# Seven layers of attention on eight cores: five step orders instead of two, the MLP's normed rows on VectorE, V's product last in its group

## The edit

Every engine's loop gets five orders: for the phases from `UNITS` on, for those with the first MLP product of the post-normed layer, for the other MLP phases, for those with the QKV products of a self layer, and for the rest. On TensorE only the MLP phases below `UNITS` get another order than before. Cut to the core:

```diff
 # TensorE, MLP phases below UNITS (both kinds alike)
     scores(j); turn_attention(j + OUT); mlp_down(j + MLP_OUT)
-    if exists(j - 1):
-        transposes(j - 1, 1)
     if turns_of(j):
         turns(j)
+    if exists(j - 1):
+        transposes(j - 1, 1)
     project(j + OUT); mlp_up(j + MLP_UP); values(j + VALUES); transposes(j, 0); qkv(j + QKV)

 # ScalarE, MLP phases below UNITS
     copy_attention(j + OUT)
-    exps(j - 1, 1)
     copy_turned(j)
+    exps(j - 1, 1)
     gelus(j + MLP_UP)
 # ... then, post-normed MLP: exps(j, 0), copy_rows(j + QKV) as before; the other MLP phases:
-    exps(j, 0)
     copy_rows(j + QKV)
+    exps(j, 0)

 # VectorE
+def mlp_norm_end(n):
+    normalised(n, mlp_norm, mlp_norm.normed[:, n % RING, :]).then_inc(mlp_h_ready.sem, 1)
 # called last in every phase whose out_n is in MLP_PRE_NORM (in phases of self QKV before rope)
 # post-normed MLP phases and the other MLP phases:
     maximum(j, 0)
-    maximum(j, 1)
     mlp_post_norm_begin(mlp_n)
+    maximum(j, 1)
 # self QKV phases: attention_post_norm_end before rope (no unit has both)
 # phases from UNITS on
+    mlp_residual(mlp_n); normalise(j + VALUES); residual(out_n); mlp_norm_begin(out_n); mlp_norm_end(out_n)
-    mlp_residual(mlp_n); residual(out_n); mlp_norm_begin(out_n); normalise(j + VALUES)

 # GpSimd
-def mlp_norm_end(n):
-    b = n % RING
-    inverse_root(n, mlp_norm)
-    pool.wait_ge(mlp_norm.root.sem, mlp_norm.root.at(n))
-    pool.tensor_scalar(mlp_norm.normed[:, b, :], x[:, stream_of(n), :], mlp_norm.mean_var[:, b, 0:1],
-                       mlp_norm.rstd[:, b:b + 1], ALU.subtract, ALU.mult).then_inc(mlp_h_ready.sem, 1)
 # MLP phases below UNITS: pre root, expand, then
-    mlp_norm_end(out_n); inverse_root(mlp_n, mlp_post_norm)
-    attention_bias(j); mlp_post_norm_end(mlp_n); inverse_root(out_n, post_norm); mlp_bias(out_n)
+    inverse_root(out_n, mlp_norm); inverse_root(mlp_n, mlp_post_norm)
+    mlp_post_norm_end(mlp_n); inverse_root(out_n, post_norm); attention_bias(j); mlp_bias(out_n)
 # phases from UNITS on
+    mlp_bias(out_n); inverse_root(out_n, mlp_norm)
 # self QKV phases
+    mlp_bias, expand, root of post_norm, pre_norm, mlp_post_norm, mlp_norm, attention_bias, mlp_post_norm_end
 # all others
+    expand, root of post_norm, pre_norm, mlp_bias, root of mlp_norm, mlp_post_norm_end,
+    attention_bias, root of mlp_post_norm

 # TensorE, qkv(n)
     if layer in SELF:
         matmul(ps_wide[:, K_COLS], ...)
-        the four matmuls of V
-    ins = matmul(ps_wide[:, Q_COLS], ...)
+    ins = matmul(ps_wide[:, Q_COLS], ...)
+    if layer in SELF:
+        the four matmuls of V, ins = the last
     ...
     ins.then_inc(qkv_ready.sem, 1)
```

More of the change, by code:

```diff
@@ L518, in _ @@
                     mlp_n, out_n, pre = j + MLP_OUT, j + OUT, j + STATS
-                    if has_mlp(j + MLP_UP):
+                    if j >= UNITS:
+                        if has_mlp(out_n):
+                            mlp_bias(out_n)
+                        if exists(out_n) and layer_of(out_n) in MLP_PRE_NORM:
+                            inverse_root(out_n, mlp_norm)
+                    elif has_mlp(j + MLP_UP) and layer_of(j + MLP_UP) in MLP_POST_NORM:
                         if has_pre_norm(pre):
@@ L524, in _ @@
                         if exists(out_n) and layer_of(out_n) in MLP_PRE_NORM:
-                            mlp_norm_end(out_n)
+                            inverse_root(out_n, mlp_norm)
                         if exists(mlp_n) and layer_of(mlp_n) in MLP_POST_NORM:
                             inverse_root(mlp_n, mlp_post_norm)
+                        if exists(mlp_n) and layer_of(mlp_n) in MLP_POST_NORM:
+                            mlp_post_norm_end(mlp_n)
+                        if exists(out_n) and layer_of(out_n) in POST_NORM:
+                            inverse_root(out_n, post_norm)
@@ new lines, in _ @@
+                        if exists(j):
+                            attention_bias(j)
+                        if has_mlp(out_n):
+                            mlp_bias(out_n)
+                    elif has_mlp(j + MLP_UP):
+                        if has_pre_norm(pre):
+                            inverse_root(pre, pre_norm)
+                        if exists(j + EXPAND):
+                            expand(j + EXPAND)
+                        if exists(out_n) and layer_of(out_n) in MLP_PRE_NORM:
+                            inverse_root(out_n, mlp_norm)
+                        if exists(mlp_n) and layer_of(mlp_n) in MLP_POST_NORM:
+                            inverse_root(mlp_n, mlp_post_norm)
+                        if exists(mlp_n) and layer_of(mlp_n) in MLP_POST_NORM:
+                            mlp_post_norm_end(mlp_n)
+                        if exists(out_n) and layer_of(out_n) in POST_NORM:
+                            inverse_root(out_n, post_norm)
+                        if exists(j):
+                            attention_bias(j)
+                        if has_mlp(out_n):
+                            mlp_bias(out_n)
+                    elif exists(j + QKV) and layer_of(j + QKV) in SELF:
+                        if has_mlp(out_n):
+                            mlp_bias(out_n)
+                        if exists(j + EXPAND):
+                            expand(j + EXPAND)
+                        if exists(out_n) and layer_of(out_n) in POST_NORM:
+                            inverse_root(out_n, post_norm)
+                        if has_pre_norm(pre):
+                            inverse_root(pre, pre_norm)
+                        if exists(mlp_n) and layer_of(mlp_n) in MLP_POST_NORM:
+                            inverse_root(mlp_n, mlp_post_norm)
+                        if exists(out_n) and layer_of(out_n) in MLP_PRE_NORM:
+                            inverse_root(out_n, mlp_norm)
@@ L531, in _ @@
                             mlp_post_norm_end(mlp_n)
[L532 to L535, removed]
                     else:
@@ L538, in _ @@
                             expand(j + EXPAND)
+                        if exists(out_n) and layer_of(out_n) in POST_NORM:
+                            inverse_root(out_n, post_norm)
                         if has_pre_norm(pre):
                             inverse_root(pre, pre_norm)
-                        if exists(out_n) and layer_of(out_n) in POST_NORM:
-                            inverse_root(out_n, post_norm)
+                        if has_mlp(out_n):
+                            mlp_bias(out_n)
+                        if exists(out_n) and layer_of(out_n) in MLP_PRE_NORM:
+                            inverse_root(out_n, mlp_norm)
+                        if exists(mlp_n) and layer_of(mlp_n) in MLP_POST_NORM:
+                            mlp_post_norm_end(mlp_n)
                         if exists(j):
@@ L546, in _ @@
                             inverse_root(mlp_n, mlp_post_norm)
[L547 to L552, removed]
                     if j == STREAMS:
@@ L659, in _ @@
                 for j in PHASES:
-                    if has_mlp(j + MLP_UP):
+                    if j >= UNITS:
+                        if exists(j + OUT):
+                            copy_attention(j + OUT)
+                        if exists(j - 1):
+                            exps(j - 1, 1)
+                        if turns_of(j):
+                            copy_turned(j)
+                        if has_mlp(j + MLP_UP):
+                            gelus(j + MLP_UP)
+                    elif has_mlp(j + MLP_UP) and layer_of(j + MLP_UP) in MLP_POST_NORM:
+                        if exists(j + OUT):
+                            copy_attention(j + OUT)
+                        for i in ctx_steps_of(j)[:-1]:
+                            if not ctx_roped(i):
+                                copy_ctx(i)
+                        if turns_of(j):
+                            copy_turned(j)
+                        if exists(j - 1):
+                            exps(j - 1, 1)
+                        gelus(j + MLP_UP)
+                        if exists(j):
+                            exps(j, 0)
+                        if exists(j + QKV) and not is_rope(j + QKV):
+                            copy_rows(j + QKV)
+                        for i in ctx_steps_of(j)[-1:]:
+                            if not ctx_roped(i):
+                                copy_ctx(i)
+                    elif has_mlp(j + MLP_UP):
+                        if exists(j + OUT):
+                            copy_attention(j + OUT)
+                        for i in ctx_steps_of(j)[:-1]:
+                            if not ctx_roped(i):
+                                copy_ctx(i)
+                        if turns_of(j):
+                            copy_turned(j)
+                        if exists(j - 1):
+                            exps(j - 1, 1)
+                        gelus(j + MLP_UP)
+                        if exists(j + QKV) and not is_rope(j + QKV):
+                            copy_rows(j + QKV)
```

(178 more changed lines are left out.)

## What the kernel has to compute

```python
# L0: pre-norm self attention, pre-norm cross attention, pre-norm MLP
x = x + attn(ln(x)) @ Wo;  x = x + attn(ln(x), ctx) @ Wo;  x = x + gelu(ln(x) @ W1 + b1) @ W2 + b2
# L1: rms-norm cross attention with rope, no MLP
x = x + attn(rope(rms(x) @ Wq), rope(ctx @ Wk), ctx @ Wv) @ Wo
# L2: post-norm: causal self attention, cross attention, MLP
x = ln(x + attn(x)); x = ln(x + attn(x, ctx)); x = ln(x + gelu(x @ W1 + b1) @ W2 + b2)
# L3: as L0, with biases and no causal mask
# attn: softmax(q @ k.T / sqrt(8)) @ v for each head; all float32; MLP hidden width 512
```

## Baseline

| | |
|---|---|
| time, median of 3 (lowest to highest) | 349.87 us (349.01 to 350.55) |
| time of the profiled execution | 349.13 us |
| its span on the slowest core, core 5 | 347.3 us |
| TensorE matmuls, busy share of the span | 87% |
| VectorE | 73% |
| ScalarE | 65% |
| GpSimd | 54% |
| TensorE's granted clock | 0.9 or more of full speed in 38 of 40 slices, 0.7 and 0.5 in the last two |

### Profiler output for the unedited kernel

How to read it: one execution, slowest core, us unless ns; L and a number is a source line. 1 busy time by engine, 2 the same in 40 slices (tenths; PEclk the granted TensorE clock), 3 DMA queues, 4 the chain that set the end, 5 groups by cost and what they waited for, 6 DMA issues and landing times.

```text
span 347.3 us, 16653 instructions; the slowest of 8 cores (341.5 to 347.3 us)
## 1 busy us (share of the span) xinstructions
PE 300.9 (87%) x7104; PEld 223.4 (64%) x7104; DVE 254.5 (73%) x693; ACT 227.4 (65%) x531; POOL 187.3 (54%) x363
## 2 busy tenths in 40 slices
PE   2699999898899898999998888999999999899865
PEld 1366656565677676666666656767776766676654
DVE  3457878856879989956788887878878899875420
ACT  2335545778898895455554448999996644798921
POOL 2658465525747664222344357888876554756340
PEclk9999999999999999999999999999999999999975
DMA  7531010320000000000000000000000000000000
GB/s 124 169 83 36 30 37 17 102 83 5 2 4 3 3 4 2 4 4 5 3 4 4 5 4 3 4 2 2 6 2 5 4 5 4 9 12 9 17 10 15
DMA packets 4824, 7.30 MB, mean 21 GB/s; under 512 B 1040, under 2 KB 3856, under 8 KB 4752
## 3 DMA queue, kind: packets, MB, share of 16 engines
q1 hardware_dynamic: 3888, 6.03, 6.4%
q10 hardware_dynamic: 864, 0.21, 0.3%
HBM read 5.72 MB, written 0.52 MB: 18 GB/s over the span
## 4 chain that ended last, share of the span: by engine, by line
PE 65%; DVE 13%; ACT 12%; issue 5%; DMA 1%; POOL 1%; DVEq 1%; SPq 0%; ACTq 0%; POOLq 0%
PE ps_scores_t L859 14%; PE ps_back L800 8%; PE ps_hidden L766 8%; PE ps_back L780 7%; PE ps_scores L730 6%; ACT probs L655 4%; PE ps_wide L822 4%; PE ps_hidden L872 4%; DVE shifted L1091 3%; PE ps_wide L820 3%; DVE row_max L1086 3%; PE ps_back L745 2%; PE ps_hidden L840 2%; PE ps_scores L716 2%; PE ps_hidden L849 2%
## 5 line engine op out<-in xcount | busy, mean ns | idle before, releaser
L655 ACT ACTIVATE probs<-ps_scores_t 128x512 f32<-128x512 f32 x112 | 66.9, 597 | 57.8 <-PE ps_scores_t L859 57.3
L1086 DVE TENSOR_REDUCE row_max<-ps_scores 128x8 f32<-128x512 f32 x112 | 71.5, 679 | 20.9 <-PE ps_scores L730 20.5
L1091 DVE TENSOR_TENSOR shifted<-ps_scores,row_max 128x512 f32<-128x512 f32 x112 | 76.6, 698 | 0.0
L859 PE MATMUL ps_scores_t<-ident,shifted 128*128 128x128 f32 x448 | 72.1, 284 | 3.9 <-DVE shifted L1091 3.1
L859 PEld LDWEIGHTS ps_scores_t<-ident,shifted 128*128 128x128 f32 x448 | 49.4, 142 | 9.3 <-DVE shifted L1091 4.1
L505 POOL TENSOR_TENSOR k_slots<-k_self,slot_mask 128x512 f32<-128x512 f32 x24 | 24.9, 1040 | 39.0 <-ACT k_self L613 32.9
L730 PE MATMUL ps_scores<-k_slots,q_rows 32*32 32x256 f32 x1792 | 42.2, 395 | 0.0
L766 PE MATMUL ps_hidden<-turned,w_mlp 128*128 128x128 f32 x192 | 29.4, 299 | 11.5 <-ACT turned L591 8.9
L766 PEld LDWEIGHTS ps_hidden<-turned,w_mlp 128*128 128x128 f32 x192 | 24.9, 203 | 16.0 <-ACT turned L591 10.5
L505 POOL TENSOR_TENSOR k_slots<-k_ctx,slot_mask 128x512 f32<-128x512 f32 x32 | 33.3, 1040 | 0.0
L465 POOL TENSOR_TENSOR x_bias<-x,rows 128x128 f32<-128x128 f32 x64 | 28.6, 455 | 5.5 <-DVE x L1119 5.5
(11 more groups left out here) (99 smaller groups left out, 560.1 us busy)
## 6 DMA issues: line engine op xcount, KB each, us to landing
w_mlp<-in_w_mlp SPq DMA_DIRECT2D x3, 512.0 KB, 3.4
rows<-in_rows SPq DMA_DIRECT2D x1, 960.0 KB, 5.7
w_qo<-in_w_qo SPq DMA_DIRECT2D x7, 128.0 KB, 2.1
ctx_t<-in_ctx SPq DMA_DIRECT2D x1, 512.0 KB, 9.4
w_ctx<-in_w_ctx SPq DMA_DIRECT2D x1, 512.0 KB, 10.2
out<-x SPq DMA_DIRECT2D x8, 64.0 KB, 1.6
w_self<-in_w_self SPq DMA_DIRECT2D x3, 128.0 KB, 2.8
x<-in_x SPq DMA_DIRECT2D x1, 384.0 KB, 6.2
```

Source lines behind the costliest of these rows:

```text
L655: nc.scalar.activation(probs[:, 4 * u:4 * u + 4, :], ps_scores_t[:, :] .rearrange("p (h t) -> p h t", t=P), ACT.Exp, scale=SCALE).then_inc ...
L859: ins = nc.tensor.transpose(ps_scores_t[:, q * P:(q + 1) * P], shifted[:, n % 2, u, q * P:(q + 1) * P], ident[:, :])
L1086: v.tensor_reduce(row_max[:, HALF_HEADS * u:HALF_HEADS * (u + 1)].rearrange("p (g s) -> p g s", s=SLOTS), half(ps_scores, u), AX_X, ALU.ma ...
L1091: v.tensor_tensor(shifted[:, n % 2, u, :].rearrange("p (g s k) -> p g s k", s=SLOTS, k=LEN), half(ps_scores, u), row_max[:, HALF_HEADS * u ...
```

## Timing with the edit

Run time went down by 2.4%.

The kernel after takes 341.18 us (median of 4 runs, 341.08 to 341.35) where the kernel before, on the same chip, took 349.70 us (349.01 to 350.55): a ratio of 0.976 with a 95% interval of 0.974 to 0.979, 8.5 us less. The profiled execution took 341.09 us with a span of 339.3 us on the slowest core, core 7.

A forecast was written before the change was run, and what follows sets the result against it. The prediction took TensorE as busiest but not full in the MLP phases, waiting on ScalarE. Terms 5 x 0.35 + 8 x 0.28 + 8 x 0.1 = 4.8 us off 349.9 gave 345.1, stated as 345.3 us, range 341.0 to 350.0.

The forecast's parts named there:

- the sum: Expected gain over 21 MLP phases: 5 x 0.35 + 8 x 0.28 + 8 x 0.1 = 4.8 us.
- V's place was counted as zero: QKV group: the order of V's product moves no work and meets no long wait, so zero gain.
- Turns ahead of transposes: MLP phases: transposes (0.60 us) cover ScalarE's copy; TensorE's wait before the first product nearly vanishes, 9.3 us at most.
- For the first MLP layer: Eight phases, 0.1 us a phase net, with VectorE taking over normed rows beside rope.
- VectorE's new normed rows: First MLP layer: VectorE takes over 0.4 us of normed rows a phase, an estimate.
- the late phases' 0.37 us a phase: TensorE's late wait before the MLP's first product, applied to the 13 phases outside the post-normed layer: 4.8 us.
- For the last MLP layer: Five phases, about 0.35 us each, as VectorE had 0.5 us to spare before the residual.
- For the post-normed layer: Eight phases, 0.28 us each, half of the 0.56 us wait, helped by GpSimd's earlier root.
- The rival: Normed rows on VectorE await GpSimd's root, delaying maxima in 16 phases, 0.4 us each: 353 us; chance of slower 0.09.

## Review

### Why the prediction was right in its direction and short in its size

The prediction was 345.3 us, between 341.0 and 350.0 us, faster with a chance of 0.74. The kernel took 341.18 us instead of 349.70 us. The direction was right, the time just inside the range, and the gain of 8.5 us nearly twice the 4.8 us of the sum. The sum put one of the two main causes at nothing.

**The main causes.** Two parts of the change carry it. First, V's four products moved to the end of the QKV group: added alone to the kernel before, this took 5.0 us off (349.63 to 344.59 us), and taken alone out of the kernel after it cost 3.1 us (344.31 us). Second, the swap in the MLP phases of the first and the last layer: TensorE turns the normed rows ahead of the second half's transposes, and ScalarE copies them ahead of the second exponential. With it undone there alone the kernel took 348.25 us, 7.1 us more; in the profiled runs the last step that writes `attn` (VectorE's attention rows, one step in each phase) came 4.4 us later on the mean of the cores, and the rest lies behind that step and in how late the slowest core was. The two do not add up to 8.5 us. Other parts of the change cost time: with the swap undone, the first MLP layer's stage took 51.57 us, where before the change it took 51.01 us, and in the post-normed layer the swap cost 0.9 us.

**V's place was counted as zero, as its order "moves no work and meets no long wait".** This is the step that failed. No work moved and no wait was met, and still the group of K, V and Q took 0.92 us instead of 1.12 us from K's start to the next work on TensorE, and 1.61 us instead of 1.91 us in the slow stretch at the start. The second self layer's stage shrank by 1.15 us with it, in every kernel that had V last and in none that had not. The start, where the first self layer's groups run, shrank by 1.8 us: about 1.0 us at the same moment of the clock's rise, the rest with a rise that came 2.8 us earlier on the mean of the cores. What inside TensorE makes the order K, Q, V shorter than K, V, Q was not tested. The rows show only that two full-width products in a row start 0.22 us apart, and that a change between full width and V's 64 columns takes 0.32 to 0.38 us; with V last there is one such change fewer inside the group.

**Turns ahead of transposes, so that TensorE's wait ahead of the MLP's first product vanishes.** The wait did vanish: 4.8 us in the first MLP layer's phases before, none after. But its length is not what the phases gained. A new wait for ScalarE, 1.5 us in all, came ahead of the transposes, and the gain of 3.0 us goes with ScalarE, which had stood 4.3 us for the transposes and now stood 1.1 us for the turns; with the swap undone it stood 4.8 us again. The prediction called TensorE the busiest engine in the MLP phases. In the first four phases of this stage it was ScalarE, with two table loads of 1.28 us in each phase: busy 22.60 of 23.72 us after, against TensorE's 21.31 us (core 5). There the swap is worth 2.9 us, in the four phases behind 0.7 us, where TensorE, VectorE and ScalarE are all 94 to 96% busy. The swap pays in full only beside another part of the change, ScalarE's copy of the query rows ahead of the first exponential: with that order undone alone, the stage took 49.12 us instead of 48.01 us.

**The terms.** For the first MLP layer the prediction counted 0.8 us, as VectorE's new normed rows would eat most of the swap; measured were 3.0 us. It took the wait there at the late phases' 0.37 us a phase; it was 0.60 us. The swap is worth 3.6 us there, and the new rows cost 1.1 us: with GpSimd making them again the stage took 46.92 us instead of 48.01 us. The direction of that cost was right (0.14 us a phase, where "over 0.4 us" of work was forecast). For the last MLP layer 1.75 us were counted and 1.04 us measured. For the post-normed layer 2.24 us were counted, and the stage got 0.45 us longer: there the turns wait until ScalarE has copied the rows of the phase before, which takes 1.2 us for a self layer, and with the turns first nothing fills that wait (TensorE stood 3.1 us for these copies). With the swap undone in that layer alone its stage was 0.9 us shorter.

**The rival** was 353 us, by VectorE's normed rows holding up the maxima in 16 phases, 0.4 us each. The rows cost 1.1 us in the first MLP layer's eight phases and brought 0.4 us in the last layer.

**What stays open.** The sums over the stages explain 6.8 us of 8.5 us. The rest lies behind the last `attn` step and in the slowest core, whose start and end scatter. For the swap undone, 2.4 of the 7.1 us are not found in the stages. Why K, Q, V is the shorter order inside TensorE is not known, nor why the clock rose earlier with it.

### What to carry to other kernels

An order of steps is worth what it does for the engine whose row of work is fullest in that stage: count that engine's own waits there, not those of the engine that is busiest over the span. Putting a step first pays only if the space that it writes is already free; check who still reads that space (here the self rows in PSUM), and order that copy with it. Narrow products between two wide ones can cost more, as they did here, than the same products at the end of the group, so the order inside a group without waits is worth one cheap run.

### What the runs showed of the hardware

The first stretch of every execution runs TensorE slowly: four transposes take 1.12 us, later 0.66 us, and scores, values and QKV products change with them. The views print a granted clock of 1.00 for windows in that stretch, but the trace has no event of the clock there: the first one on every core is a rise to the full level, 2.4 GHz, and TensorE's durations fall at that moment. One transpose of normed rows takes 0.42 us in the slow stretch, 0.27 us behind it, and again 0.42 us at the end of the kernel after on core 5, where the granted clock reads 0.50, the level of 1.2 GHz. The rise came anywhere from 18.9 to 28.4 us over the 16 cores of the two profiles; on core 5 before it came at 26.3 us, and TensorE had been busy 7.9 us of the 10 us from 10 to 20 us. With V last, cores that rose near 20 us reached phase 5 at 46.3 to 46.7 us and cores that rose between 25.2 and 26.0 us at 48.2 to 48.9 us. The Trainium skill, "TensorE: Matmul & The Clock Gate" (section "What's actually happening"), says that "the default state is throttled, and activity releases the throttle", and that the moment varies by half a microsecond. The trace agrees with the first, as each core's first event is a rise; the moment scattered far more, over 8.4 us before and 6.8 us after.

The end has the mirror image. In the kernel after, the time from the last `attn` step to the end is 15.8 us on cores 5 and 7 and 13.0 us on core 0, for the same instructions. Windows of the end, core 5 and then core 0 (columns: window, its length, busy us of PE, PEld, DVE, ACT and POOL, each with its instructions, granted clock, DMA share, GB/s):

```profile
326.00:339.00 13.00, 8.00 (x36) 6.69 (x35) 1.70 (x6) 2.81 (x10) 1.19 (x3) 0.59 0.05 15
```

```profile
326.00:339.00 13.00, 6.32 (x44) 5.07 (x43) 2.42 (x9) 2.93 (x11) 2.08 (x6) 0.90 0.05 15
```

The eight matmuls of the last MLP product took 2.08 us on core 5 and 1.16 us on core 0. The clock fell to the lower level, 1.2 GHz, at 328.4 us on core 5 and at 336.3 us on core 0. Ahead of the first slow product, at 328.78 us, TensorE of core 5 had stood 0.64 us for the normed rows and 1.23 us for ScalarE. Core 0 had the same two waits at the same steps and kept the full level for the rest of its products, so these waits alone do not decide it. Three products of eight matmuls ran slowly on cores 5 and 7, 0.9 us each, which makes the 2.8 us. The kernel's time hangs on this by less: core 0, which had started late, ended at 338.1 us without it, 1.2 us ahead of the slowest core, 7.
